# A quarter of the pair products with samples on partitions, summed by ScalarE; turns and tower in one PSUM bank

**Profiler page.** The page is one execution under the profiler, slowest core; times in us unless marked ns, Lnnn a source line. Parts: engine busy times, 40 slices in busy tenths (PEclk is TensorE's granted clock), DMA queues, the critical chain, the costliest instruction groups (busy, mean ns, idle before and its releaser), DMA issues.

```text
span 922.3 us, 11302 instructions
## 1 busy us (share of the span) xinstructions
PE 867.5 (94%) x4608; PEld 309.9 (34%) x4608; DVE 632.2 (69%) x580; ACT 69.3 (8%) x113; POOL 484.0 (52%) x518
## 2 busy tenths in 40 slices
PE   0269999989999999999999999999999999999999
PEld 0123333333333333333333333333333333333333
DVE  0147888868824888888852788888881588888850
ACT  0000000000011000100011000001001100000001
POOL 6777777757772677667770677777772300000000
PEclk9979999999999999999999999999999999999999
DMA  2254322211110111111110111111110000000000
GB/s 77 71 153 98 74 49 73 72 21 27 27 27 10 24 26 26 29 25 26 26 26 2 21 25 25 28 25 26 27 25 10 12 1 1 1 1 1 1 1 0
DMA packets 22475, 28.15 MB, mean 31 GB/s; under 512 B 10772, under 2 KB 11540, under 8 KB 22424
## 3 DMA queue, kind: packets, MB, share of 16 engines
q0 software_dynamic: 16384, 16.81, 9.9%
q1 hardware_dynamic: 6032, 10.62, 4.0%
q10 hardware_dynamic: 8, 0.01, 0.0%
HBM read 27.40 MB, written 0.01 MB: 30 GB/s over the span
## 4 chain that ended last, share of the span: by engine, by line
PE 91%; POOL 6%; issue 2%; DMA 0%; DVE 0%; ACT 0%; POOLq 0%; DVEq 0%
PE ps_t L304 50%; PE ps_z L317 25%; PE ps_t L333 8%; POOL x_rows L240 6%; PE ps_x L265 4%; PE ps_t L341 3%; PE ps_t L347 1%; DVE product L393 0%; PE ps_x L273 0%; DMA x_rows<-tbl,ids_sb 0%; DMA ids_sb<-ids 0%; DVE extra_sb L376 0%; ACT z_sb L419 0%; ACT h_sb L442 0%; POOL ident L249 0%
## 5 line engine op out<-in xcount | busy, mean ns | idle before, releaser
L393 DVE TENSOR_TENSOR product<-ps_t,x_sb 128x1024 f32<-128x1024 f32 x512 | 596.1, 1218 | 216.5 <-PE ps_t L304 216.3
L240 POOL DMA_INDIRECT x_rows<-tbl,ids_sb x512 | 483.3, 944 | 241.7 <-issue 161.8
L304 PE MATMUL ps_t<-x_sb,k_sb 64*128 64x512 f32 x2048 | 493.7, 612 | 0.0
L304 PEld LDWEIGHTS ps_t<-x_sb,k_sb 64*128 64x128 f32 x2048 | 183.7, 187 | 270.7 <-issue 156.5
L317 PE MATMUL ps_z<-product,selector 128*32 128x512 f32 x2048 | 247.4, 601 | 1.3 <-DVE product L393 1.3
L317 PEld LDWEIGHTS ps_z<-product,selector 128*32 128x32 f32 x2048 | 53.6, 109 | 174.4 <-issue 103.3
L265 PE MATMUL ps_x<-ident,x_rows 128*128 128x128 f32 x256 | 44.2, 298 | 49.4 <-DMA x_rows<-tbl,ids_sb 48.6
L415 ACT COPY x_sb<-ps_x 128x512 f32<-128x512 f32 x64 | 37.5, 586 | 518.7 <-PE ps_x L265 518.7
L376 DVE TENSOR_REDUCE extra_sb<-x_rows 128x8 f32<-128x512 f32 x64 | 43.2, 677 | 42.2 <-DMA x_rows<-tbl,ids_sb 42.2
L333 PE MATMUL ps_t<-z_sb,w_sb 128*128 128x512 f32 x160 | 70.5, 597 | 0.0
L265 PEld LDWEIGHTS ps_x<-ident,x_rows 128*128 128x128 f32 x256 | 28.3, 146 | 97.8 <-issue 44.7
(11 more groups left out here) (12 smaller groups left out, 4.3 us busy)
## 6 DMA issues: line engine op xcount, KB each, us to landing
k_sb<-kg SPq DMA_DIRECT2D x16, 512.0 KB, 3.7
x_rows<-tbl,ids_sb POOLq DMA_INDIRECT x512
w_sb<-w SPq DMA_DIRECT2D x1, 1280.0 KB, 8.4
w_sb<-w SPq DMA_DIRECT2D x1, 512.0 KB, 9.0
ids_sb<-ids SPq DMA_DIRECT2D x1, 192.0 KB, 4.7
extra_sb<-dense SPq DMA_DIRECT2D x4, 32.0 KB
ids_sb<-ids SPq DMA_DIRECT2D x1, 64.0 KB, 2.0
y<-h_sb ACTq DMA_DIRECT2D x4, 2.0 KB
```

Source lines behind the costliest of these rows:

```text
L240: nc.gpsimd.indirect_dma_start(x_rows[:, g % GSLOTS, t, at:at + D], None, tables[f], bass.IndirectOffsetOnAxis(ap=ids_sb[:, c, n:n + 1], a ...
L304: ins = pe.matmul(ps_t[:, bank + side, :], k_sb[rows, u, :], x_sb[rows, (c * ROWS + left // 2) % XSLOTS, :], start=True, stop=True)
L393: dve.tensor_tensor(product[:, g % PSLOTS, :, :], ps_t[:, bank:bank + 2, :], right, ALU.mult).then_inc(product_ready, 1)
```

**Old kernel.**

- median of three runs: 925.93 us (923.98 to 925.96)
- profiled execution, its own time: 924.03 us
- span of its trace, granted clock: 922.3 us, 0.991
- PE busy: 867.5 us (94%)
- DVE busy: 632.2 us (69%), 580 instructions
- ACT busy: 69.3 us (8%), 113 instructions
- POOL busy: 484.0 us (52%)
- chain that ended last: PE 91%, POOL 6%, issue 2%

**Task.**

```python
e = stack([tbl_f[ids[:, f]] for f in range(32)], axis=1)      # 2048 x 32 x 64, fp32
z = sum(e, axis=-1)                                            # 2048 x 32
outer = einsum('bpd,pde,bpe->bp', e[:, II], kernels, e[:, JJ]) # 496 pairs i < j, kernels 496 x 64 x 64
h = concatenate([z, outer, dense_ctx], axis=1)                 # 2048 x 544
h = maximum(h @ W_top1 + b_top1, 0)                            # 512
h = maximum(h @ W_top2 + b_top2, 0)                            # 256
y = h @ W_top3                                                 # 1
```

**Change tried.** In each chunk the pairs of features 0 to 7 with features 16 to 31 (128 of the 496) leave the units. They become 32 "cross" users of the same double banks: the samples of a tile are the stationary side, the kernels of eight pairs the moving one, so that samples are on partitions; VectorE multiplies by the gathered rows of features 0 to 7 (kept in `octet`), and ScalarE adds up 64 columns at a time, 16 sums to a cross user. The sums are turned once per chunk into their own input bank of layer 1. Units per chunk fall from 128 to 96 and bursts from 32 to 24. The tower leaves the double banks for the bank of the turns, a step at a time, ordered by one pair of semaphores. Buffers and the places of turns, tower and cross users in the list change with it.

```diff
-UNITS = [(m, a) for r in range(0, ROWS, 2) for m, n in ((r, r), (r + 1, r + 2)) for a in range(n)]
+OCTET = 8
+OROWS = OCTET // 2
+CROSS_FROM = 8
+CROSS = (ROWS - CROSS_FROM) * TILES
+UNITS = [(m, a) for r in range(0, ROWS, 2) for m, n in ((r, r), (r + 1, r + 2))
+         for a in range(OROWS if m >= CROSS_FROM else 0, n)]
-GSLOTS = 4
+GSLOTS = 3
-PSLOTS = 8
-XSLOTS = ROWS + ROWS // 2
+PSLOTS = 7
+CSLOTS = 3
+XSLOTS = 18
-MLP_AT = {5: "h1 first", 7: "h1 second", 10: "h2", 13: "y"}
-AHEAD, EVERY = 92, 7
+TOWER_AT = {-1: ("extra",), 0: ("cross turn",), 1: ("h1", 0), 2: ("h1", 1), 3: ("h1", 2), 4: ("h1", 3),
+            5: ("h2", 0), 6: ("h2", 1), 7: ("y",)}
+TURN_AT = {6: 5, 7: 9, 8: 14, 9: 23, 10: 33, 11: 37, 12: 42, 13: 46, 14: 54, 15: 58,
+           16: 66, 17: 70, 18: 74, 19: 78, 20: 82, 21: 86}
+def cross_at(c, n):
+    m = CROSS_FROM + n // TILES
+    return max(row_start(m), 33 + 1.93 * n) if c == 0 else 20 + 2.35 * n
...
+            if n < CROSS and u >= cross_at(c, n):
+                order.append(("cross", c * CROSS + n))
+                users += 1
+                due.append((users + LAG, ("cross sum", c * CROSS + n, 0)))
+                due.append((users + LAG + 1, ("cross sum", c * CROSS + n, 1)))
...
+            def stage1_cross(v):
+                slot_free(("cross", v))
...
+                for side in range(2):
+                    rows = slice(side * D, side * D + D)
+                    ins = pe.matmul(ps_t[:, bank + side, :],
+                                    x_sb[rows, (c * ROWS + m) % XSLOTS, t * P:(t + 1) * P],
+                                    kc_sb[rows, m - CROSS_FROM, :], start=True, stop=True)
+                ins.then_inc(cross_ready, 1)
...
+            def turn_cross(c):
+                pe.wait_ge(cross_summed, 2 * CROSS * (c + 1))
+                aux_free(("cross turn", c))
...
+            def layer1(c, n):
+                aux_free(("h1", c, n))
...
+                    ins = pe.matmul(ps_x[:], w1_sb[:, k, n * P:(n + 1) * P], z_sb[:, k, :],
...
+            def multiply_cross(v):
+                c, n = divmod(v, CROSS)
+                t = n % TILES
+                dve.wait_ge(cross_ready, v + 1)
+                if v >= CSLOTS:
+                    dve.wait_ge(cross_summed, 2 * (v - CSLOTS + 1))
+                bank = 2 * SLOT[("cross", v)]
+                right = octet[:, c % 2, t:t + 1, :].to_broadcast([P, 2, OCTET * D])
+                dve.tensor_tensor(cross_product[:, v % CSLOTS, :, :], ps_t[:, bank:bank + 2, :], right,
+                                  ALU.mult).then_inc(cross_product_ready, 1)
...
+            def sum_cross(v, half):
+                c, n = divmod(v, CROSS)
+                m, t = n // TILES, n % TILES
+                act.wait_ge(cross_product_ready, v + 1)
+                if n == 0 and half == 0 and c > 0:
+                    act.wait_ge(aux_filled, AUX[("cross turn", c - 1)] + 1)
+                for f in range(OCTET):
+                    terms = cross_product[:, v % CSLOTS, half, f * D:(f + 1) * D]
+                    at = (2 * m + half) * OCTET + f
+                    ins = act.activation(terms, terms, ACT.Copy, accum_out=cross_sb[:, t, at:at + 1])
+                ins.then_inc(cross_summed, 1)
```

More of the change, by code:

```diff
@@ L61, in unit_rights, with row_start, last_plain @@
     return (m - 1, m) if a == m else (m, m)
-def last_unit(g):
-    c, m = divmod(g, ROWS)
-    return c * NU + (UNITS.index((ROWS - 1, m)) if m < ROWS - 2 else NU - 1)
+def row_start(m):
+    return next(u for u, (r, _) in enumerate(UNITS) if r >= m)
+def cross_at(c, n):
+    m = CROSS_FROM + n // TILES
+    return max(row_start(m), 33 + 1.93 * n) if c == 0 else 20 + 2.35 * n
+def last_plain(m):
+    reads = [u for u in range(NU) if m in (*unit_rights(u), *(f // 2 for f in unit_lefts(u)))]
+    return reads[-1]
 def whole_order():
     order = []
+    due = []
     turned = 0
+    users = 0
     def turn():
@@ L80, in turn, with may_turn, tower @@
         turned += 1
+    def may_turn(g, u):
+        if turned >= PAIRS:
+            return False
+        c, m = divmod(turned, ROWS)
+        c_at = c if m >= 6 else c - 1
+        if c == 0 or (g, u) < (c_at, TURN_AT[m if m >= 6 else m + ROWS]):
+            return False
+        if turned >= XSLOTS:
+            old_c, old_m = divmod(turned - XSLOTS, ROWS)
+            return (g, u) > (old_c, last_plain(old_m) + 1) and (old_m < CROSS_FROM or g > old_c)
+        return True
+    def tower(k):
+        for c, at in ((k // BURSTS - 1, k % BURSTS), (k // BURSTS, k % BURSTS - BURSTS)):
+            if c >= 0 and at in TOWER_AT:
+                step = TOWER_AT[at]
+                order.append((step[0], c, *step[1:]))
+                return True
+        return False
@@ L82, in whole_order, with settle @@
+    def settle(c, u):
+        nonlocal due
+        for at, event in [d for d in due if d[0] <= users]:
+            order.append(event)
+            if event[0] == "burst" and not tower(event[1]) and may_turn(c, u):
+                turn()
+        due = [d for d in due if d[0] > users]
     turn()
     turn()
[L84 to L89, removed]
-                turn()
-        if ROWS <= turned < PAIRS and g >= AHEAD + EVERY * (turned - ROWS):
-            if turned < XSLOTS or g > last_unit(turned - XSLOTS):
-                turn()
[L94 to L108, removed]
@@ L109, in whole_order @@
-    order.append(("burst", ALL // BURST - 1))
-    for step in MLP_STEPS:
-        order.append(("mlp", CHUNKS - 1, step))
-    return order
[L115 to L125, removed]
@@ L128 @@
-ORDER = checked_order()
-USERS = [e for e in ORDER if e[0] in ("unit", "mlp")]
+    for c in range(CHUNKS):
+        n = 0
+        for u, (m, a) in enumerate(UNITS):
+            if c == 0 and turned < ROWS:
+                first = OROWS if m >= CROSS_FROM else 0
+                if a == (max(first, m - 3) if m < TURN_EARLY else first):
+                    turn()
+            while turned <= c * ROWS + m:
+                turn()
+            order.append(("unit", c * NU + u))
+            users += 1
+            if u % BURST == BURST - 1:
+                due.append((users + LAG, ("burst", (c * NU + u) // BURST)))
+            settle(c, u)
+            if u < 32 and u % 4 == 0 and order[-1][0] == "unit" and may_turn(c, u):
+                turn()
+            if n < CROSS and u >= cross_at(c, n):
+                while turned <= c * ROWS + CROSS_FROM + n // TILES:
+                    turn()
+                order.append(("cross", c * CROSS + n))
+                users += 1
+                due.append((users + LAG, ("cross sum", c * CROSS + n, 0)))
+                due.append((users + LAG + 1, ("cross sum", c * CROSS + n, 1)))
+                n += 1
+                settle(c, u)
+        assert n == CROSS
@@ L130 @@
+    users += 2 * LAG
+    settle(CHUNKS, 0)
+    c = CHUNKS - 1
+    for at in sorted(TOWER_AT)[1:]:
+        step = TOWER_AT[at]
+        order.append((step[0], c, *step[1:]))
+    return order
+ORDER = whole_order()
+PLACE = {e: n for n, e in enumerate(ORDER)}
+USERS = [e for e in ORDER if e[0] in ("unit", "cross")]
 SLOT = {e: n % TSLOTS for n, e in enumerate(USERS)}
 BEFORE = {e: USERS[n - TSLOTS] if n >= TSLOTS else None for n, e in enumerate(USERS)}
-EXTRAS = {e[1]: sum(x[0] == "extra" for x in ORDER[:n]) for n, e in enumerate(ORDER) if e[0] == "turn"}
@@ L136, in program, with unit_before @@
-def program(nc, ids, dense, tables, kg, w1, w2, columns, y):
+AUX = {e: n for n, e in enumerate(e for e in ORDER if e[0] in ("turn", "extra", "cross turn", "h1", "h2", "y"))}
+TOWER = [("h1", 0), ("h1", 1), ("h1", 2), ("h1", 3), ("h2", 0), ("h2", 1)]
+def unit_before(g):
+    c, m = divmod(g, ROWS)
+    return c * NU + last_plain(m), (c * CROSS + (m - CROSS_FROM + 1) * TILES - 1 if m >= CROSS_FROM else None)
+def program(nc, ids, dense, tables, kg, kc, w1, w2, columns, y):
     ctx = ExitStack()
@@ L173, in program, with rows_of, row_before @@
         gathered = [sem(f"gathered{s}") for s in range(GSLOTS)]
+        octet_in = [sem(f"octet_in{s}") for s in range(2 * OROWS)]
         may_gather = sem("may_gather")
-        turned = sem("turned")
-        x_ready = sem("x_ready")
+        aux_filled = sem("aux_filled")
+        aux_emptied = sem("aux_emptied")
         k_loaded = [sem(f"k_loaded{b}") for b in range(KBLOCKS)]
+        kc_loaded = [sem(f"kc_loaded{b}") for b in range(CBLOCKS)]
         t_ready = sem("t_ready")
+        cross_ready = sem("cross_ready")
         product_ready = sem("product_ready")
+        cross_product_ready = sem("cross_product_ready")
+        cross_summed = sem("cross_summed")
         sums_done = sem("sums_done")
         z_summed = sem("z_summed")
-        extra_turned = sem("extra_turned")
-        extra_copied = sem("extra_copied")
         z_copied = sem("z_copied")
[L185 to L190, removed]
         y_stored = sem("y_stored")
         WEIGHTS = 3 * 16
+        def rows_of(g):
```

(233 more changed lines are left out.)

53 lines of the change are left out of this document (35 added, 18 removed).

**Forecast.** The prediction took TensorE to bound the kernel: 59 us from removed bursts, less about 2 for turns, 10 for VectorE waits and 10 for the last tower, left 37; a few us for ScalarE in chunk 0 gave 892 us, range 866 to 955.

**Effect.** Change in run time: -4.5%.

| | before | after |
|---|---|---|
| median | 924.95 us (4 runs) | 882.92 us (4 runs, 882.29 to 883.89) |
| ratio, 95% interval | | 0.9546 (0.9532 to 0.9561) |
| span of the profiled execution, granted clock | 922.3 us, 0.991 | 881.9 us, 0.986 |
| PE busy | 867.5 us (94%) | 822.4 us (93%) |
| DVE busy | 632.2 us (69%) | 630.6 us (72%) |

A forecast was written before the change was run, and what follows sets the result against it.

The forecast's parts named there:

- 32 bursts of selector matmuls: On TensorE's chain: removing 32 of 128 bursts at 1.85 us each saves 59 us, nearly all on the path.
- First matmuls and multiplications stay the same: Whole kernel: both stay at 512 double banks, so TensorE's 3.63 us and VectorE's 4.62 us per four units stay.
- about 10 us of waits for VectorE: Cross stretch of a chunk: VectorE needs about 122 us against TensorE's 126, giving back about 10 us in all.
- Four more turns, 2 us: On the path: four additional turns give back about 2 us of the saving.
- The tower passing one bank step by step, 10 us: End of the kernel: the last tower uses one bank step by step behind the last sums, costing about 10 us.
- ScalarE's sum, taken at 200 to 230 ns: ScalarE's 2,048 sums of 64 columns: 200 to 230 ns each, costing a few us in chunk 0.
- The other side, 300 ns a sum and 1,000 us: ScalarE needs about 150 us where a chunk gives 125; VectorE and TensorE wait, about 1,000 us; slower had 0.33.

**Why the prediction was right in direction and range, and where it missed.**

The prediction was 892 us in a range of 866 to 955, faster at 0.62; measured were 882.92 us, 42.0 us faster where 33 were forecast.

- **The main cause: 32 bursts of selector matmuls left TensorE, which sets the pace.** The prediction counted 32 x 1.85 = 59 us from the chain. With eight bursts of every chunk issued twice in the changed kernel it took 932.41 us, 49.5 us more, and the repeat of a chunk (from one copy of the output y to the next) went from 202.72 to 216.43 us, that of before (216.4 to 216.6). So a burst is worth 1.71 us when it stands right behind another, and 32 of them 55 us; the 1.85 us of the chain hold the step from units to burst as well. That the same time returns with the bursts, while cross users, VectorE and ScalarE stay as they are, shows the cause.
- **First matmuls and multiplications stay the same.** So it was: VectorE's busy time went from 632.2 to 630.6 us, and a cross user (a double bank whose products lie with samples on partitions) takes 0.86 us on TensorE in the chain, as a unit does, and up to 1.13 us next to one of the other kind or a burst.
- **The step that failed: about 10 us of waits for VectorE,** taken off because its 122 us of work in the stretch of a chunk that holds cross users came close to TensorE's 126. A later chunk lost very little: its repeat fell by 13.7 to 13.9 us, and eight bursts measured alone cost 13.71. At three places in it the chain does run through VectorE, 3.6 us each time, but TensorE does an estimated 3.4 us of work in that time, so some 2 us are lost in the whole run; elsewhere VectorE waits 0.75 us for TensorE every few users. That the three double banks between the two engines even this out fits these rows, but no run had another number of them. This term, mis-sized by nearly its whole amount, is the largest part of the 9 us that the forecast fell short.
- **Four more turns, 2 us.** The turn of the cross sums takes 0.59 to 0.64 us, so four take some 2.4.
- **The tower passing one bank step by step, 10 us.** Measured 8.1 us: from the copy of the last bank of sums to the end 36.2 us in place of 28.1. With the last tower in banks of its own the kernel took 876.91 us, 6.0 less. With the tower's move alone, made in the kernel before, the time rose by 6.6 us to 931.1: this part of the change only costs. Against that kernel the rest of the change, the cross users with their sums above all, gains 48 us.
- **ScalarE's sum, taken at 200 to 230 ns.** Measured were 239 ns, above that, and below the 250 for which the prediction saw room (the time that TensorE's own work in that stretch leaves for one sum) in a later chunk. In chunk 0 it saw room for 205. There ScalarE was busy for 119.75 of the 120 us from 120 to 240, and yet the loss is about 2 us: with every second sum left out the kernel took 880.83 us, 2.1 less, and the later chunks did not move. The loss came out small as forecast, but not by its arithmetic: with room for 205 ns, some 480 sums of 239 ns would have cost an estimated 16 us. The room was mis-sized; from the 2 us it was an estimated 235 ns. By the Trainium skill, "ScalarE: Activation LUTs", section "What ACT_TABLE_LOAD costs", a 64-column ACTIVATE with immediate operands takes an estimated 186 + 53 = 239 ns, and 93 ns less where it follows another. The trace agrees with the first, as the record takes 244 ns; the starts of two sums lie 239 ns apart and not 146, with the read of the accumulator between.
- **The other side, 300 ns a sum and 1,000 us,** did not come about, but the margin was narrow: at 239 ns ScalarE is full in chunk 0 and busy for 92.5 of 100 us in a later one (540 to 640 us).

Between the two spans lie 40.4 us: 48.5 us were gained up to the copy of the last bank of sums (894.2 to 845.7 us), and 8.1 lost behind it. With the bursts put back this copy is at 894.4 us again, so the 48.5 us go with the bursts. They are 6 less than 55, and all 6 are missing in chunk 0: one of its bursts runs while the kernel waits for gathered rows, ScalarE's sums cost about 2 us, and in the profile of the kernel after the granted clock was 0.52 from 75 to 80 us, where a burst took 3.49 us, against 1.00 and 1.85 us with the bursts put back, which makes about 3. The turns and the waits for VectorE, an estimated 3 to 4 us up to there, do not show in this: layer 3, 1.82 us in the kernel before and 0.66 in the kernel after, saves about as much in three chunks.

That 33 us forecast and 42 measured lie so close is in part luck. The sum counted 59 us for bursts that brought 48.5, and on the other side took off 10 us for VectorE where some 2 were lost, and 10 us at the end in place of 8.1.

**What to carry to other kernels.**

When one engine sets the pace, work that leaves it is worth nearly its own time in the chain, even where the engine it goes to needs far longer for it, as long as that engine keeps up: 55 us of selector matmuls, worth 49.5, became 489 us (2,048 x 239 ns) on a ScalarE that had been busy for 8%. Count the room of the receiving engine stretch by stretch, with the distance of two starts as the price, since overlapping records add up to too much. A change of two parts is worth taking apart: here the shared bank cost 6 to 7 us at the end, and giving the last tower the banks that the units no longer need won 6 of them back.

**What the runs showed of the hardware.**

- A sum of 64 columns by ScalarE shows as two records of 244 and 190 ns that overlap to 239 ns; a copy of 512 columns takes 582 ns, so eight sums of 64 cost 1.9 us, three times a copy of their 512 columns.
- The same burst of selector matmuls took 1.85 us at a granted clock of 1.00, and 3.49 us where it was 0.52 (75 to 80 us of the kernel after).
- The last layer in four column groups of 128 samples (16 records) took 0.66 us at the end of the kernel after; as one row of 512 samples (4 records) it took 1.82 us in the kernel before.
